# First edge stage of a two-layer graph network: VectorE's register loads of the tile numbers move from in front of the one-hot passes to behind the scans

## The edit

The tile numbers of the step before are read into registers by `unpack_tiles`, with two loads for four numbers. The call moves from behind the copy of the destinations, where the one-hot passes come next, into `scans`, between the reduction of line 923 and the wait for the maximum of line 926. Where no following step is scanned, it is made in the step itself.

```diff
-                def scans(i, u, base):
+                def scans(i, u, base, past=None):
...
                     v.tensor_reduce(kS[:, :, :], pK.rearrange("p (n j c) -> p n j c", j=CH, c=KPARTS), X, ALU.add
                                     ).then_inc(m_v, 1)
+                    tiles = unpack_tiles(v, s, RING * past[0] + past[1]) if past else []
                     v.wait_ge(m_v, base + 1)
                     v.tensor_tensor(mx[:, :], fwd[:, :], bwd[:, :], ALU.max).then_inc(m_mx, 1)
                     v.wait_ge(m_v, base + 2)
                     v.tensor_tensor(z[:, 0, :, :], qcol[:, u % 2, :, :], kS[:, :, :], ALU.add).then_inc(m_v, 1)
+                    return tiles
...
                     if following:
-                        scans(*following, base)
+                        tiles = scans(*following, base, past)
                         base = base + LINKS_S
+                    else:
+                        tiles = unpack_tiles(v, s, b - 1)

                     if ahead:
                         copy_destinations(*ahead)
-                    tiles = unpack_tiles(v, s, b - 1) if past else []
```

## What the kernel has to compute

```python
h = x @ Wv + bv
q = h @ wq + bq
k = h @ wk + bk
e = q[src] + k[dst]
c = jnp.where(e > 0, e, NEG_SLOPE * e)
m = jax.ops.segment_max(c, dst, num_segments=n)
ex = jnp.exp(c - m[dst])
s = jax.ops.segment_sum(ex, dst, num_segments=n)
attn = ex / s[dst]
msg = h[src] * attn[:, None]
out = jax.ops.segment_sum(msg, dst, num_segments=n)
```

## The kernel as it stood

| what | value |
|---|---|
| median of 3 runs | 7070.83 us (7063.25 to 7070.98) |
| profiled execution, its own time | 7062.23 us |
| its span | 7060.4 us |
| VectorE busy | 5024.9 us (71%) |
| TensorE matmuls busy | 5355.1 us (76%) |
| granted TensorE clock, 1000 to 1400 us | 0.77 |
| VectorE busy in the same 400 us | 295.31 us |
| TensorE matmuls busy in the same 400 us | 272.04 us |

### Its profile

One profiled execution on the slowest core, in us unless ns is written; L12 is line 12 of the kernel. 1 busy time (PEld: TensorE's weight loads), 2 busy tenths in 40 slices (PEclk: granted clock), 3 DMA queues, 4 the chain that ended last, 5 costly groups with the idle time before them and its releaser, 6 DMA issues. The chain is left out here.

```text
span 7060.4 us, 144917 instructions
## 1 busy us (share of the span) xinstructions
PE 5355.1 (76%) x25670; PEld 4118.4 (58%) x25671; DVE 5024.9 (71%) x16299; ACT 3711.2 (53%) x11067; POOL 3901.5 (55%) x4602
## 2 busy tenths in 40 slices
PE   7466666676766676699989877777777877776499
PEld 4244444444444443399975566666666666654398
DVE  5677777777777777533336788988888988888622
ACT  4344444444444444433321488888887888864133
POOL 4576666666666664200001577777777777754122
PEclk9677777777777777699999999999998999987699
DMA  5444444444444444411125788888888888865211
GB/s 147 112 123 115 115 111 114 115 112 115 112 115 112 114 114 137 162 54 55 53 81 186 246 287 287 287 286 289 288 286 288 285 289 289 287 219 187 80 54 48
DMA packets 625116, 1192.57 MB, mean 169 GB/s; under 512 B 109668, under 2 KB 336856, under 8 KB 624438
## 3 DMA queue, kind: packets, MB, share of 16 engines
q0 software_dynamic: 235392, 727.07, 33.8%
q1 hardware_dynamic: 283524, 310.13, 14.4%
q10 hardware_dynamic: 105778, 151.69, 6.7%
HBM read 1051.00 MB, written 137.48 MB: 168 GB/s over the span
## 5 line engine op out<-in xcount | busy, mean ns | idle before, releaser
L710 POOL DMA_INDIRECT e_R<-hq_d,e_idx x1664 | 1622.2, 975 | 859.0 <-issue 492.7
L1790 POOL DMA_INDIRECT h_R<-qv_d,h_idx x1856 | 1757.3, 947 | 555.2 <-issue 523.7
L1841 PE MATMUL h_pA<-h_R,h_OH 128*128 128x256 f32 x3712 | 1022.2, 437 | 498.5 <-ACT h_OH L1890 412.8
L797 PE MATMUL e_pA<-e_R,e_W 128*128 x3712 | 1365.3, 530 | 17.8 <-issue 5.2
L1841 PEld LDWEIGHTS h_pA<-h_R,h_OH 128*128 128x128 f32 x3712 | 798.5, 220 | 720.9 <-ACT h_OH L1890 389.8
L797 PEld LDWEIGHTS e_pA<-e_R,e_W 128*128 128x128 f32 x3712 | 941.4, 267 | 211.5 <-issue 15.5
L1826 PE MATMUL h_pK<-h_kt,h_OHT 128*128 128x256 f32 x3712 | 846.8, 381 | 20.6 <-DMA h_kt<-k_d 13.6
L1826 PEld LDWEIGHTS h_pK<-h_kt,h_OHT 128*128 128x128 f32 x3712 | 705.3, 191 | 124.5 <-DVE h_prod L1918 14.9
L836 ACT ACTIVATE e_ab<-e_dab 128x8 f32<-128x8 f32 x232 | 48.3, 208 | 1377.9 <-DVE e_dab L976 1377.9
L1890 ACT ACTIVATE h_OH<-h_OH,h_ssum,h_minus 128x128 f32<-128x128 f32 x1856 | 739.5, 480 | 7.8
L1918 DVE TENSOR_TENSOR h_prod<-h_pK,h_R 128x1024 f32<-128x1024 f32 x464 | 561.7, 1221 | 241.6 <-DMA h_R<-qv_d,h_idx 224.7
(11 more groups left out here) (343 smaller groups left out, 9127.0 us busy)
## 6 DMA issues: line engine op xcount, KB each, us to landing
h_kt<-k_d SPq DMA_DIRECT2D x928, 128.0 KB
e_drow<-drow_d ACTq DMA_DIRECT2D x232, 256.0 KB
h_drow<-drow_d SPq DMA_DIRECT2D x232, 256.0 KB, 5.7
h_R<-qv_d,h_idx POOLq DMA_INDIRECT x1856
e_R<-hq_d,e_idx POOLq DMA_INDIRECT x1664
x_d<-f_x SPq DMA_DIRECT2D x98, 256.0 KB, 3.1
gxrow<-x_d SPq DMA_DIRECT2D x98, 256.0 KB, 2.6
qv_d<-p_qvk ACTq DMA_DIRECT2D x98, 256.0 KB, 2.1
```

The source lines that it names most:

```text
L710: g.indirect_dma_start(R[:, r, j, :], None, s.hq_d[:, :], bass.IndirectOffsetOnAxis(ap=idx[:, cycle, r, j:j + 1], axis=0)).then_inc(m_g[k] ...
L797: last = pe.matmul(pA[:, u % 2, half, n % 2, :], W[:, u % 2, n * CH + j, :], R[:, ds(slots[n], 1), j, 0:D], start=j == 0, stop=j == CH - 1)
L1790: g.indirect_dma_start(R[:, r, n // CH, n % CH, :], None, s.qv_d[:, :], bass.IndirectOffsetOnAxis(ap=idx[:, k, r, n:n + 1], axis=0)).then_ ...
L1841: last = pe.matmul(pA[:, n // 2, n % 2, :], OH[:, u % 2, n * CH + j, :], R[:, u % DEEP, n, j, D:], start=j == 0, stop=j == CH - 1)
```

## On the chip

Run time stayed within half a per cent, down by 0.47%.

The changed kernel takes 7037.82 us (median of 6 runs, 7034.54 to 7041.16) against 7070.9 us for the kernel before on the same chips (6 runs): a ratio of 0.9953 with a 95% interval of 0.9940 to 0.9966, or 33 us less. The forecast was 7015 us, 55 us less.

What follows compares the result with a forecast made beforehand. The loop between VectorE and TensorE in the first edge stage bounds each step, with line 937 limiting the gain. 0.9 + 4 x 0.3 = 2.1 us a round, 29 rounds about 60 us, taken as 55: 7015 us, between 6975 and 7055.

Steps and rivals of the forecast that it cites:

- the loads pass under the scans: First edge stage, VectorE: register loads mostly hidden under two queued scans and a reduction; about 0.5 us left delays the maximum.
- the gate: Line 937, the addition reading e_pM: already waits in 85 of 195 steps, 50.8 us in all; nothing won there.
- the seven steps between branches: First edge stage, line 937: up to 0.6 us where sums were quicker, perhaps 0.3 over such steps, counted 4 x 0.3.
- the step behind the branch: First step behind the loop's branch: of 1.6 us, delayed maximum takes 0.5, transposes some 0.2; about 0.9 us stay won.
- The turn's sum: Round of eight steps in the edge stage: 0.9 + 4 x 0.3 = 2.1 us won; 29 rounds give about 60 us.
- The way to a slower kernel: VectorE's loads wait for its emptied queue: maximum 1.4 us later, line 937 about 0.4 us a step, 7160 us; slower: 0.09.

## Looking back

### Why the side and the range were right and the gain was 33 us instead of 55

**Main cause of the outcome.** The kernel became 33 us faster and not more, because the loads did leave VectorE's way, but its chain to the next step starts with the addition that reads the transposed maxima, and TensorE writes those only behind the first half of its sums. VectorE's idle time in front of the one-hot passes fell from 322.9 to 11.0 us over the run, while the wait of that addition for TensorE rose from 69.1 to 245.3 us and a new wait of 64.5 us came in front of the maximum: 241 of the 312 us came back as waits, and VectorE's instructions were busy 41.6 us longer. That TensorE's order is the holder was shown by moving its transposes a quarter of the sums earlier: there the same two loads are worth 184 us (6990.29 us with the loads at the old place, 6806.65 us with them moved), against 33 us in the order as it is.

The groups by line over the whole run hold these waits (count, then busy us and mean ns of one, then the idle time before and what ended it). Of the kernel before, line 909 makes the one-hot passes and 937 the addition:

```profile
L909 DVE TENSOR_SCALAR e_OH<-iota_b,e_dcol 128x128 bf16<-128x128 bf16 x1856 | 425.4, 270 | 322.9 <-issue 314.4 <-DVE e_dcol L891 8.5
...
L937 DVE TENSOR_TENSOR e_z<-e_pM,e_kS 128x8 f32<-128x8 f32 x232 | 37.8, 163 | 70.3 <-PE e_pM L773 69.1
```

Of the changed kernel, line 927 makes the maximum and 939 the addition:

```profile
L909 DVE TENSOR_SCALAR e_OH<-iota_b,e_dcol 128x128 bf16<-128x128 bf16 x1856 | 435.3, 270 | 11.0
...
L927 DVE TENSOR_TENSOR e_mx<-e_fwd,e_bwd 4x256 f32<-4x256 f32 x232 | 96.8, 417 | 64.5 <-DVE e_kS L923 64.4
...
L939 DVE TENSOR_TENSOR e_z<-e_pM,e_kS 128x8 f32<-128x8 f32 x232 | 38.3, 165 | 245.4 <-PE e_pM L773 245.3
```

**Right: the loads pass under the scans.** The prediction held that the loads would run while queued scans keep VectorE busy, and leave about 0.5 us in front of the maximum. They left 0.29 us in the mean of the steady steps (57.1 us in 194 waits), instead of 1.43 us of idle time before. The Trainium skill, in "Perfetto Trace Analysis", section "Sequencer Loop", has the sequencer push engine instructions into a queue and start executing control instructions in its microcode. The trace agrees for these loads, as behind two queued scans of 0.67 and 0.65 us only 0.29 of the 1.43 us were left.

**Right: the gate.** It was forecast that the addition that reads the transposed maxima (e_pM), which in 85 of 195 steps already waited, would limit the gain. After the change it waits in 154 of 198.

**Wrong in size: the seven steps between branches.** A turn of the loop is eight steps, and one of them stands behind the branch. Of the other seven the prediction gave four 0.3 us each and three nothing, so 1.2 us a turn. The timelines give 0.06 us to each of the seven in the mean, 0.43 us a turn. The wait between the transposes and the addition did shrink by nearly the forecast amount, from 0.62 to 0.47 us a step, 1.06 us in seven. But the prediction took the stretch from the start of the totals to the transposes as fixed, and that grew from 3.61 to 3.68 us, 0.49 us in seven, and the rest of the step by 0.02. The means hide that the steps differ. Where this stretch was under 2.8 us, a step took 10.02 us before (4 of 170) and 9.05 us after (21 of 172); where it was over 3.8 us, 10.80 us before (83) and 10.76 us after (106). So a step with quick sums was about 1 us shorter and one with slow sums hardly, and slow ones became more frequent. With 16 matmuls of constants ahead of the totals, which made more steps quick, such steps took 10.05 us with the loads at the old place (44) and 9.24 us with them moved (28). The granted clock of the stage, 600 to 2600 us, went from 0.76 to 0.74. That the longer stretch goes with the lower clock fits; what lowered it is not shown.

**Wrong in size: the step behind the branch.** Forecast 0.9 us, and the timelines give 0.66. The addition moved 1.34 us closer to the start of the transposes (forecast 1.4, from 1.6 less 0.2), but the maximum that they need came later and moved them back by 0.60 us (forecast 0.5), because there TensorE waits for VectorE: its wait for the maximum rose from 27.1 to 42.9 us over the run, in 27 steps each time. The rest of that step grew by 0.09 us, which the prediction had at nothing.

**The turn's sum.** 0.66 + 0.43 = 1.09 us instead of 2.1; 29 turns make 32 us instead of 60. Both terms were too large; the time still lies in the forecast range, 6975 to 7055 us, because its upper end was only 16 us under the kernel before.

**The way to a slower kernel did not come.** It needed loads that wait until VectorE's queue is empty and hold the maximum for 1.4 us; it was held for 0.29 us in the mean.

**Left open.** How the 33 us divide between the steps. With the loads moved in the first of eight steps alone the kernel took 7034.6 us, with them moved in the other seven alone 7046.27 us, beside 7074.79 us before: 40 and 29 us by the medians, which together are twice what the whole change brings. Why the parts don't add is not shown.

### What to carry to other kernels

When an idle stretch is taken out of one engine, ask first which instruction behind it reads another engine's result, and when that result is ready in the trace: the gain is at most the distance between the two and not the length of the stretch. Here the addition came only 0.15 us closer to that result in the mean of seven steps out of eight, because the other engine did some 1.5 us of sums, which could as well come later, ahead of 0.37 us of transposes that VectorE waited for. Where a removed wait comes back one instruction later, the order on the engine that is waited for is the next thing to change; the two moves together brought 261 us (6806.65 against 7067.5 us), and separately 33 and 77.

### What the runs showed of the hardware

- With 16 matmuls of constants in TensorE's idle wait of each step, the mean granted clock of the stage rose from 0.74 to 0.81 in the changed kernel, and yet the totals and the first half of the sums behind them hardly quickened (3.68 to 3.61 us). In the kernel before, the same matmuls took the clock from 0.76 to 0.80 and that stretch from 3.62 to 3.35 us. So the mean clock of a stretch doesn't say which of its instructions had it. The timeline of the changed kernel shows the eight matmul records of a first half at 3.78 us in one step and at 1.99 us in the next:

```profile
1514.91 3.78 PE L797 MATMUL e_pA<-e_R,e_W 128*128 x8
...
1525.57 1.99 PE L797 MATMUL e_pA<-e_R,e_W 128*128 x8
```

- A shorter step went with a higher granted clock in one pair and with a lower one in the other, all over 600 to 2400 us. With the transposes behind a quarter of the sums, moving the loads took the clock from 0.73 to 0.77 and the normal step from 10.05 to 9.15 us; with the transposes behind half of the sums, it took the clock from 0.76 to 0.74 and the step from 10.44 to 10.37 us.
- Two changes of place on the same engine, in disjoint steps, did not add here: 28 to 47 us with the loads moved in the first step of eight alone and 17 to 34 us in the other seven alone, but 24 to 42 us in all eight.
